# GNN layer with attention: residual additions of the last stage on GpSimd, two of sixteen normalizations on VectorE

**Trace summary.** How to read it: one execution, slowest core, us unless ns; L and a number is a source line. 1 busy time by engine, 2 the same in 40 slices (tenths; PEclk the granted TensorE clock), 3 DMA queues, 4 the chain that set the end, 5 groups by cost and what they waited for, 6 DMA issues and landing times.

```text
span 2038.3 us, 26714 instructions
## 1 busy us (share of the span) xinstructions
PE 1418.5 (70%) x7940; PEld 1074.5 (53%) x7940; DVE 1283.8 (63%) x4634; ACT 865.6 (42%) x1849; POOL 1365.6 (67%) x1215
## 2 busy tenths in 40 slices
PE   4666665666666666648988898899889889980000
PEld 3444444444444444436777777777777777760000
DVE  5777782333333333337777777777787787765997
ACT  1111111111111111115656665665565566564898
POOL 7777715666666666655777777787777777754342
PEclk8777776666666666659999999999999999995555
DMA  8999978777777777736666666666666666544675
GB/s 234 292 293 290 293 237 186 183 177 174 176 183 174 176 181 178 174 104 175 147 158 163 149 148 154 157 149 142 162 156 138 157 162 145 141 89 130 237 239 174
DMA packets 322964, 365.79 MB, mean 179 GB/s; under 512 B 159531, under 2 KB 252163, under 8 KB 322821
## 3 DMA queue, kind: packets, MB, share of 16 engines
q1 hardware_dynamic: 256965, 276.91, 44.9%
q0 software_dynamic: 65856, 87.18, 24.8%
HBM read 236.59 MB, written 146.56 MB: 188 GB/s over the span
## 4 chain that ended last, share of the span: by engine, by line
DVE 32%; PE 16%; issue 4%; ACT 2%; DMA 1%; POOL 1%; DVEq 0%; SPq 0%; ACTq 0%; POOLq 0%
DVE arena L805 8%; PE bank L1101 7%; DVE arena L919 3%; PE bank L1047 3%; DVE arena L833 2%; PE bank L1050 2%; PE bank L1061 2%; PE bank L1057 2%; DVE arena L879 2%; DVE arena L903 1%; DVE arena L836 1%; DVE arena L906 1%; DVE arena L828 1%; DVE kept_x L836 1%; DVE kept_c L848 1%
## 5 line engine op out<-in xcount | busy, mean ns | idle before, releaser
L474 POOL DMA_INDIRECT arena<-m_table,ptr x392 | 397.7, 1015 | 121.3 <-issue 121.3
L546 POOL DMA_INDIRECT sum_table<-arena,put_sum x196 | 310.4, 1584 | 99.5 <-issue 56.5
L518 POOL DMA_INDIRECT node_table<-arena x196 | 207.4, 1058 | 142.7 <-ACT arena L593 96.8
L474 POOL DMA_INDIRECT arena<-node_table,dst_t x196 | 188.9, 964 | 82.3 <-issue 49.1
L583 ACT ACTIVATE arena<-bank 96x512 f32<-96x512 f32 x49 | 29.1, 594 | 478.8 <-PE bank L1010 478.8
L474 POOL DMA_INDIRECT kept_x<-x,arena x196 | 188.6, 962 | 60.0 <-issue 59.4
L1030 PE MATMUL bank<-arena 128*96 128x512 f32 x98 | 98.1, 1104 | 185.6 <-DVE arena L780 185.6
L601 ACT ACTIVATE arena<-bank 96x512 f32<-96x512 f32 (+1 forms) x294 | 153.1, 538 | 145.3 <-PE bank L1050 78.0
L828 DVE TENSOR_TENSOR arena<-bank,arena 96x512 f32<-96x512 f32 x147 | 99.6, 677 | 163.3 <-ACT arena L601 163.3
L1061 PEld LDWEIGHTS bank<-w2r,arena 97*128 97x128 f32 x1176 | 151.5, 192 | 93.1 <-DVE arena L828 66.2
L1050 PEld LDWEIGHTS bank<-ident,arena 128*96 128x96 f32 x1176 | 148.8, 167 | 87.6 <-issue 84.5
(11 more groups left out here) (137 smaller groups left out, 3402.5 us busy)
## 6 DMA issues: line engine op xcount, KB each, us to landing
arena<-node_table SPq DMA_DIRECT2D x98, 576.0 KB, 4.7
node_table<-arena SPq DMA_DIRECT2D x49, 768.0 KB
arena<-src_line SPq DMA_DIRECT2D x98, 256.0 KB, 4.0
sum_table<-arena SPq DMA_DIRECT2D x51, 400.0 KB, 6.6
arena<-sum_table SPq DMA_DIRECT2D x48, 400.0 KB, 3.8
arena<-cut_line SPq DMA_DIRECT2D x98, 192.0 KB, 4.4
arena<-x_columns SPq DMA_DIRECT2D x98, 192.0 KB, 3.8
node_table<-x SPq DMA_DIRECT2D x48, 384.0 KB, 6.1
```

What stands on the lines that cost most here:

```text
L474: return pool.indirect_dma_start(out=into, out_offset=None, in_=table, in_offset=bass.IndirectOffsetOnAxis(ap=idx, axis=0)).then_inc(done, 16)
L518: pool.indirect_dma_start(out=node_table, in_=m12[:, b % 3, j, :], in_offset=None, out_offset=bass.IndirectOffsetOnAxis(ap=put_agg[:, t:t ...
L546: pool.indirect_dma_start(out=sum_table, in_=sums[:, b % 2, j, :], in_offset=None, out_offset=bass.IndirectOffsetOnAxis(ap=put_sum[:, t:t ...
```

**Starting point.**

- median of 3 runs: 2038.02 us (2035.64 to 2039.34)
- the profiled execution: 2040.08 us, its span 2038.3 us
- busy over the span: PE 70%, VectorE 63%, ScalarE 42%, GpSimd 67%
- 1900 to 2000 us, inside the last stage: VectorE 91.92 us, ScalarE 90.32 us, GpSimd 40.55 us, PE 0; DMA 236 GB/s, share 0.70
- first multiplication of GpSimd in the last stage: begins at 1857.29 us
- last normalizations of ScalarE: begin at 2029.70 us, for 5.83 us

**Reference program.**

```python
def _layernorm(x, axis=-1, eps=1e-05):
    m = jnp.mean(x, axis=axis, keepdims=True)
    v = jnp.var(x, axis=axis, keepdims=True)
    return (x - m) / jnp.sqrt(v + eps)

def _egnn_conv(x, src, dst, edge_attr, W_msg, W_edge, W_root, b):
    msg = x[src] @ W_msg + edge_attr @ W_edge
    agg = jax.ops.segment_max(msg, dst, num_segments=x.shape[0])
    agg = jnp.where(jnp.isneginf(agg), 0.0, agg)
    return agg + x @ W_root + b
```

```python
q = (embeds[rows] @ qW).reshape(e, HEADS, dh)
k = (embeds[cols] @ kW).reshape(e, HEADS, dh)
v = (embeds[cols] @ vW).reshape(e, HEADS, dh)
scores = jnp.clip(jnp.einsum('ehd,ehd->eh', q, k), -10.0, 10.0)
exp_s = jnp.exp(scores)
norms = jax.ops.segment_sum(exp_s, rows, num_segments=nvar)[rows]
w = exp_s / (norms + 1e-08)
res = jax.ops.segment_sum(w[:, :, None] * v, rows, num_segments=nvar).reshape(nvar, d)
return embeds + res

x = _layernorm(x + _L0_gnn_ref(...))          # this is x1
x = _layernorm(x + _L1_gnn_ref(x, ...))
```

**Change tried.**

- GpSimd, in each step behind its multiplication, adds `x1` to the result in two instructions (`kept_c`, `kept_x`); VectorE's two instructions that multiplied `x1` by 2 and added are gone. GpSimd now waits for the normalizations of step g-2 before it writes `last_pre`.
- The `x1` that is kept is already doubled: the long stage's square root is taken of `0.25 * var + EPS / 4`, so its reciprocal, scale and shift are twice as large. The query weights are multiplied by 0.25 and the value weights by 0.5 once in the setup, which takes the doubling out of the attention.
- Of the 16 normalizations of a step, those of rows 7 and 15 are made by VectorE, behind its scale and shift; ScalarE makes 14. The store waits for both (`f_rest_made`).

```diff
@@ -57,6 +57,7 @@
     ALONG = 4 * TG
     LAST = UNITS * TG // ALONG
     TAIL = (N - (UNITS - 1) * GE) // TG
+    ON_DVE = (7, 15)
     SAME = TG * (TG + 1) // 2 * P
     assert TILES * P == EP and G * TG == TILES and NP >= N + P and 2 * CH == TILES
     assert D + DE == P and HEADS * DH == D and TAIL * TG == N - (UNITS - 1) * GE
@@ -83,6 +84,7 @@
 
         ident = sb("ident", [P, P])
         eps = sb("eps", [P, 1])
+        quarter_eps = sb("quarter_eps", [P, 1])
         w1r = sb("w1r", [D + 1, D])
         w2r = sb("w2r", [D + 1, D])
         wqkv = sb("wqkv", [D, 3 * D])
@@ -331,6 +333,7 @@
         f_rstd_made = sem("f_rstd_made")
         f_shift_made = sem("f_shift_made")
         f_out_made = sem("f_out_made")
+        f_rest_made = sem("f_rest_made")
 
         PUT = 16 * TG
         LOADS = 16
@@ -458,6 +461,7 @@
                 b = g - 3
                 if b >= 0:
                     wait(sp, f_out_made, b + 1)
+                    wait(sp, f_rest_made, b + 1)
                     if b < LAST:
                         for w, (v, count) in enumerate(last_views(out, b, D)):
                             sp.dma_start(v, last_out[:, b % 2, w * 8:w * 8 + 8, :].rearrange("p (v r) d -> p v r d", r=TG)
@@ -477,6 +481,7 @@
             nc.gpsimd.memset(zeros[:], 0.0).then_inc(zeros_made, 1)
             nc.gpsimd.memset(ident[:], 0.0).then_inc(consts_made, 1)
             nc.gpsimd.memset(eps[:], EPS)
+            nc.gpsimd.memset(quarter_eps[:], EPS / 4)
             nc.gpsimd.memset(ones[:], 1.0)
             nc.gpsimd.memset(mean_of[0:D, :], 1.0 / D)
             whole = TILES // SLOTS * SLOTS
@@ -555,6 +560,15 @@
                     by_head, by_head,
                     inv_den[:, g % 2].rearrange("p (r h) -> p r h", h=HEADS)[:, :, :, None].to_broadcast(
                         [P, ALONG, HEADS, DH]), ALU.mult).then_inc(f_res_made, 1)
+                count = TG * min(2, (UNITS - 4 * g) // 2)
+                pool.wait_ge(f_res_made, g + 1)
+                wait(pool, f_out_made, g - 1)
+                wait(pool, f_rest_made, g - 1)
+                for w, kept in ((0, kept_c), (1, kept_x)):
+                    made = nc.gpsimd.tensor_tensor(
+                        last_pre[:, g % 2, w * 8:w * 8 + count, :], kept[:, g * 8:g * 8 + count, :],
+                        last_sums[:, g % 2, w * 8:w * 8 + count, 0:D], ALU.add)
+                made.then_inc(f_pre_made, 1)
 
         @block.scalar
         def _(act):
@@ -621,8 +635,8 @@
                 s, b1_, b2_ = g - 1, g - 1, g - 2
                 if 0 <= s <= G:
                     wait(act, l_var_made, s + 1)
-                    nc.scalar.activation(var[:, s % 2, :], var[:, s % 2, :], ACT.Sqrt,
-                                         bias=eps[:, 0:1]).then_inc(l_std_made, 1)
+                    nc.scalar.activation(var[:, s % 2, :], var[:, s % 2, :], ACT.Sqrt, scale=0.25,
+                                         bias=quarter_eps[:, 0:1]).then_inc(l_std_made, 1)
                 if 0 <= b2_ < G:
                     wait(act, e_clip_made, b2_ + 1)
                     wait(act, e_joined, b2_)
@@ -674,6 +688,8 @@
                 wait(act, f_shift_made, g + 1)
                 wait(act, *turn(f_stored, g - 2, 32))
                 for r in range(ALONG):
+                    if r in ON_DVE:
+                        continue
                     made = nc.scalar.activation(last_out[:, u, r, :], last_pre[:, u, r, :], ACT.Identity,
                                                 scale=last_rstd[:, u, r:r + 1], bias=last_shift[:, u, r:r + 1])
                 made.then_inc(f_out_made, 1)
@@ -710,7 +726,10 @@
             link(nc.vector.tensor_scalar(src_up[:], put_sum[:], 1.0, None, ALU.add))
             dve.wait_ge(chunks_made, 1)
             dve.wait_ge(means_made, 1)
-            nc.vector.tensor_tensor(wqkv[:], wqkv[:], bank[3][0:D, 0:3 * D], ALU.subtract).then_inc(centered, 1)
+            link(nc.vector.tensor_tensor(wqkv[:], wqkv[:], bank[3][0:D, 0:3 * D], ALU.subtract))
+
+            nc.vector.tensor_scalar(wqkv[:, 0:D], wqkv[:, 0:D], 0.25, None, ALU.mult)
+            nc.vector.tensor_scalar(wqkv[:, 2 * D:3 * D], wqkv[:, 2 * D:3 * D], 0.5, None, ALU.mult).then_inc(centered, 1)
 
             for g in range(G + 1):
                 u, b = g % 2, g - 1
@@ -942,15 +961,13 @@
                     dve.wait_ge(f_rstd_made, b + 1)
                     nc.vector.scalar_tensor_tensor(last_shift[:, v, :], last_mean2[:, v, :], -0.5, last_rstd[:, v, :],
                                                    ALU.mult, ALU.mult).then_inc(f_shift_made, 1)
-                if g <= LAST:
-                    count = TG * min(2, (UNITS - 4 * g) // 2)
-                    wait(dve, f_res_made, g + 1)
-                    wait(dve, f_out_made, g - 1)
-                    for w, kept in ((0, kept_c), (1, kept_x)):
-                        made = nc.vector.scalar_tensor_tensor(
-                            last_pre[:, u, w * 8:w * 8 + count, :], kept[:, g * 8:g * 8 + count, :], 2.0,
-                            last_sums[:, u, w * 8:w * 8 + count, 0:D], ALU.mult, ALU.add)
-                    made.then_inc(f_pre_made, 1)
+                    dve.wait_ge(f_shift_made, b + 1)
+                    wait(dve, *turn(f_stored, b - 2, 32))
+                    for r in ON_DVE:
+                        made = nc.vector.tensor_scalar(last_out[:, v, r, :], last_pre[:, v, r, :],
+                                                       last_rstd[:, v, r:r + 1], last_shift[:, v, r:r + 1],
+                                                       ALU.mult, ALU.add)
+                    made.then_inc(f_rest_made, 1)
 
         @block.tensor
         def _(pe):
```

**Outcome.** New time over old: 1.0184, so slower.

The changed kernel took 2078.07 us (median of 6 runs, 2068.43 to 2083.25) against 2037.62 us of the kernel before (median of 6 as well); the ratio is 1.0184, 95% interval 1.0153 to 1.0215. It is 40 us slower, where 12 to 13 us of gain were forecast. The two profiled executions have spans of 2075.7 and 2038.3 us.

What follows compares the result with a forecast made beforehand. The two-step ring was taken as the limit, 6.26 us a step against 6.79: 0.53 saved over some 23 steps, 12.2 us, first step losing 1.0, last ending 0.7 to 1.5 earlier; 2025.5 us, range 2019 to 2032.

Steps and rivals of the forecast that it cites:

- What limits the step before the change: Last stage, kernel before: VectorE and ScalarE both full at 6.79 us a step, GpSimd idle for 4 us of it.
- The ring over two steps: Last stage: additions of step g overwrite what ScalarE reads in step g-2; links sum to 12.51 us, 6.26 a step.
- The step of the prediction that failed: Last stage, within the two-step sum: VectorE's variance was put at 1.01 us, from the trace of the kernel before.
- The size of the additions: GpSimd, last stage: additions take as long as its multiplication over as many elements, 2.79 us more, 5.6 in all.
- plain additions that stream both operands: Strongest way to no gain or loss: 5.6 us a pair, GpSimd 8.4 a step, about 2078 us; slower 0.06.
- The normalizations moved to VectorE: Last stage: two normalizations cost VectorE an estimated 0.35 us a step, leaving it 5.4; ScalarE's normalizations fall to 5.10.

**Why the prediction was wrong.**

**The main cause.** A gain of some 12 us to 2025.5 us was forecast; the kernel took 2078.07 us, 40 us more than before, all of it in the last stage (from GpSimd's first multiplication to ScalarE's last normalizations 215.7 us instead of 172.4). The change put additions on GpSimd that read SBUF, and while one of them ran, VectorE's small two-input instructions (0.17 us each, five for the variance and one for the shift) and its tensor_scalar (one tensor and scalars) did not run. In the kernel before, GpSimd idled for 4 us of each step just while VectorE did that work, and its multiplication ran beside VectorE's statistics, which were not held back. After the change the two met in every step: in one, two variance instructions took 1.67 and 1.72 us and ScalarE's square root waited for them; in the next, the shift took 1.45 us and VectorE's two normalizations 2.00 instead of 0.57. A step took 8.62 us on average instead of 6.79. The strongest evidence is the kernel before with the same amount of additions put into GpSimd's idle time, into a scratch that nobody waits for: it took 2118.31 us, ratio 1.0399, with the variance's instructions at 1.79 and 1.71 us. The counterpart is the changed kernel with memsets of nearly the same total time (3.51 us) in place of the additions: 2041.3 us, with both late variance instructions and the shift back at 175 ns in all 25 steps.

**Which instructions wait for which.** VectorE's two-input instructions took up to 1.72 us beside additions in the changed kernel and 175 ns beside memsets. Its tensor_scalar of 64 elements took 1373 ns in the mean beside memsets and 186 to 189 with GpSimd idle, and its reciprocal, with one input, 553 ns everywhere. The Trainium skill, "SBUF — State Buffer", section "Who interferes with whom", states that VectorE and GpSimd share one pair of SBUF ports, which whoever comes first holds for a whole instruction, and that "A DVE instruction with two SBUF inputs contends with a GpSimd instruction that reads SBUF", not with one that only writes; tensor_scalar, in the fast modes that use both ports, contends with either. The runs agree with each of these, though no trace names the mode in which tensor_scalar ran. A memset differs from an addition in that it neither reads nor computes, and no run here separates the two; it is the Trainium skill that names the reading.

**What limits the step before the change: right.** It said that VectorE and ScalarE were both full at 6.79 us a step. With the additions back on VectorE and only the normalizations moved, a step was 7.39 us: VectorE was indeed the limit, 0.57 us more on it came through in full, and the 0.7 us that ScalarE was spared gave nothing back.

**The ring over two steps: the links were right, three of its terms were too small.** The additions of a step wait for the normalizations of two steps before, whose buffer they overwrite. The prediction summed normalizations' end, additions, statistics, variance, square root and normalizations to 12.51 us for two steps. The chain of the changed kernel runs through the same links, and takes 17.24:

| link | forecast us | measured us | from |
|---|---|---|---|
| to GpSimd | 0.09 | 0.13 | 1940.06 to 1940.19 |
| additions | 2.79 | 3.56 | 1940.19 to 1943.75 |
| to the statistics | 0.05 | 0.92 | to 1944.67 |
| statistics | 2.63 | 2.62 | to 1947.29 |
| variance | 1.01 | 4.05 | to 1951.34 |
| square root to normalizations | 0.84 | 0.84 | to 1952.18 |
| 14 normalizations | 5.10 | 5.12 | to 1957.30 |

Of the 4.73 us that are missing, 3.04 are the variance, held back by the additions of the next step. The step of the prediction that failed is the one that carried the durations of VectorE over from a trace in which GpSimd stood idle beside them: it put the variance at 1.01 us, and it took 4.05. 0.87 us lie ahead of the statistics: VectorE's own two normalizations, 0.57 us when free, took 2.00 beside the second addition, and the denominators came after them. Only 0.77 us come from additions that are longer than forecast.

**The ring itself was not what cost the time.** With a third buffer, so that the additions no longer wait for the normalizations of two steps before, a step took 8.70 us and the kernel 2081.22 us. There GpSimd worked 6.45 us of each step and idled 2.25, waiting for the inverted denominators; VectorE makes these only behind the variance, which had waited for both additions, and behind the square root, the shift and its two normalizations.

**The size of the additions: too small.** It was taken from the multiplication, 2.79 us for 1536 elements, whose second operand is one value repeated over 24 elements. The additions took 1.80 us for 768 each, 3.6 in all. The prediction did name plain additions that stream both operands as the way to a loss, and put that at 5.6 us for a pair and 2078 us in sum; the time came out there by luck, by another mechanism: at the 3.56 us measured, the same ring would be 13.3 us for two steps, 6.64 a step, still under 6.79.

**The normalizations moved to VectorE: not free.** The forecast gave them 0.35 us a step on a VectorE with room to spare; they took 0.57, and the room was used up by waiting. Moved alone, onto the full VectorE of before, they cost 13.2 us of the last stage. With the additions alone on GpSimd, and all 16 normalizations on ScalarE, the kernel took 2063.87 us, 27.7 us more in the last stage; so on top of the additions the normalizations cost 15.6 of the 43.3. The traces show how: with 14 of them ScalarE finished sooner, so GpSimd's additions began sooner, every second time in the midst of the variance. With all 16 on ScalarE the additions came after the variance and caught one instruction a step (the shift, 1.46 us), and a step took 7.85 us.

**The sign that stood in the trace before.** The first variance instruction took 0.37 us in nearly every step, its twins with the same shapes 0.17; in one step it began at 1946.63 and ended at 1947.00, and GpSimd's multiplication ended at 1946.96 (1944.17 and 2.79 us). In the last step, with no multiplication beside it, it took 0.19. That fits the same wait, in the one place where such instructions of the two engines touched. The prediction summed these durations and did not ask why one of them was twice the others. Timeline of the kernel before:
```profile
1946.63 0.37 DVE L810 TENSOR_TENSOR arena<-arena 128x16 f32<-128x16 f32 x1
1946.92 0.17 DVE L811 TENSOR_TENSOR arena<-arena 128x16 f32<-128x16 f32 x1
...
2026.77 0.19 DVE L810 TENSOR_TENSOR arena<-arena 128x16 f32<-128x16 f32 x1
```

**What stays open.** The profiled execution of the changed kernel was 5.2 us shorter ahead of the last stage; with only the normalizations moved it was 9.9 us shorter there. No run isolates either, and whole runs of the kernel before differ by more. Whether an order of instructions exists in which GpSimd's additions fall only beside the statistics was not tried; the statistics last 2.6 us and the additions 3.6.

**What to carry to other kernels.**

Work moved from VectorE to GpSimd can cost VectorE more than it takes off, unless the moved work and VectorE's two-input instructions and tensor_scalars stay apart in time. Before moving it, list what VectorE does in GpSimd's idle time, and count each of these in it as waiting for the end of a GpSimd instruction that reads SBUF. Small instructions in the critical chain suffer most: 0.17 us became 1.7, the length of the other engine's instruction. An idle engine is tested cheaply by giving it the work with nobody waiting for it: if the time rises, the gap was not free. And instructions of one shape with two durations in a trace are worth a look at what ended when the longer one ended.

**What the runs showed of the hardware.**

- A GpSimd addition of 768 f32 elements a partition with both operands streamed took 1.79 to 1.85 us in nearly all cases and one of 384 took 0.99, so some 2.1 ns an element; the multiplication of 1536 with a repeated operand took 2.79 us, under 1.9 ns an element with everything in it. The Trainium skill, "GPSIMD Engine Reference", section "3.1 Elementwise — side-by-side cycle accounting", gives about 2.6 cycles an element at 1.2 GHz for an addition, by which an estimate is 2.2 ns; the trace agrees. Why the multiplication is quicker no run shows.
- The wait goes both ways. In nearly all steps it was VectorE's instructions, shorter and started later, that waited, and GpSimd's additions took 1.79 to 1.85 us with VectorE's work beside them and 1.80 where VectorE was idle. But in the first step of the kernel before with the added idle-time additions, VectorE's long addition (0.95 us when free) got in between the two of GpSimd, ended at 1859.96, and GpSimd's second addition, begun at 1859.11, took 2.51 us instead of 1.80.
- In the gap between two additions in a row the VectorE instruction that waits gets through, and one that starts only after the second addition has begun waits for that one too: so in the changed kernel two additions of 1.8 us caught two instructions of the variance, 3.4 us in sum. With all 16 normalizations on ScalarE, a tensor_scalar that followed the shift at once got through as well: it took 0.18 us in the same gap, and the second addition took 1.84.
- Statistics (2.59 to 2.65 us for 16 beside the multiplication, 2.65 with GpSimd idle, in the last step before) and reciprocals (553 ns) were not held back by GpSimd.
